# Attention and mixture-of-experts layer: input in four pieces with normalisation on ACT, and block rows scattered to token order during the expert blocks

## The chip, the cores and the metric

The kernel runs on one core of a Trainium2 chip. The metric is device time in microseconds (us) of one execution. Before the change it took 1010.26 us, the median of three runs (1009.93 to 1013.68). A core has a matrix engine (PE), a vector engine (DVE), a scalar engine (ACT), GpSimd (POOL) and SyncE (SP). DMAs are issued here by SP and POOL, and after the change by ACT too; 16 DMA engines carry them out.

## The reference

x is 4 x 1024 tokens of 128 values. Two steps follow each other.

- `x = x + attention(layernorm(x))`: 16 heads of 8 values, keys and values through a latent of 64, rotary positions, and a mask by pages of 32 (a query sees its own page and the earlier ones).
- `x = x + ffn(layernorm(x))`: a softmax router picks the 2 best of 8 experts for each token and weights them with their softmax values; an expert is `silu(x @ gate) * (x @ up) @ down` with 512 hidden values. A shared expert with 256 hidden values is added for each token.

```python
combine = (jax.nn.one_hot(topk_i, E, dtype=xt.dtype) * topk_w[..., None]).sum(axis=1)
a = jax.nn.silu(g) * u
eo = jnp.einsum('enf,efd->end', a, down_k)
y = jnp.einsum('end,ne->nd', eo, combine)
shared = jax.nn.silu(xt @ sh_gate) * (xt @ sh_up) @ sh_down
return (y + shared).reshape(b, s, d)
```

All is computed in float32, but for the scores of attention, whose operands are split into three bf16 parts.

## The kernel before

Tokens lie in 32 tiles of 128 (`NT`), four tiles make a chunk (`NCH` = 8), eight a batch (`TB`). Each engine has its own program, and semaphores are the only order between them. The stages:

1. **Start** (0 to 91 us). SP loads x in two halves (L380, L381), then eleven small tensors (L386). DVE takes the statistics of all 32 tiles (L747), reorders columns of wq and wk (`permute`, L752, L758), and turns the statistics into mean and 1/deviation (`moments`); the root is ACT's (L607). Per chunk DVE normalises (L785), PE transposes (L1009), ACT copies (L594), PE projects (L1023 to L1032), DVE multiplies by cosine and sine (L806, L807), POOL adds (L541), and ACT, DVE and POOL split the sum into bf16 parts (L626, L794, L599, L533). SP stores the parts of a chunk (L408). After chunk 1 it issues the 36 loads of the first three head groups (L420), and only then stores chunk 2.
2. **Attention** (91 to 532 us), which the change does not touch.
3. **Second normalisation and routing** (532 to 599 us). DVE normalises a chunk (L874), POOL copies it to `xn2_all` (L568), PE computes the router's products, DVE picks two experts and counts. Each of the 8192 pairs of token and expert gets a place in `x_scr`: an expert's pairs lie together, padded to blocks of 128, so there are at most 71 blocks (`NBLK`). The softmax weights go to `top_w`.
4. **Scatter** (599 to 682 us). POOL issues 64 indirect DMAs (L577), one for each tile and choice. Beside them the shared expert runs.
5. **Blocks** (682 to 916 us). For each block m: a load (`block_in`, L486), a transpose on PE (L1216, the turn) and its copy on ACT (L692), gate and up on PE (L1223, L1224), silu on ACT (L698), the product on DVE (L969), four transposes (L1229), a copy on DVE (L973), down on PE (L1237), the output's copy on ACT (`block_y`, L703), a store to `y_scr` (`block_out`, L490). The expert's number is read into a register of PE (L1210) once for gate and up and once for down.
6. **End** (916 to 1009 us). POOL gathers both outputs of each token with 64 indirect DMAs (L585). DVE multiplies by the weight and adds (L996), SP stores the result (L514).

What sets the order in the blocks is that each program goes slot by slot. PE's slot m is:

```python
def slot(m, par, lap):
    block_hidden(m, par)
    if not (isinstance(m, int) and m + 1 >= NBLK):
        block_turn(m + 1, 1 - par, lap + par)
    if not (isinstance(m, int) and m < 2):
        block_down(m - 2, par)
    if not (isinstance(m, int) and m < 1):
        block_act_turn(m - 1, 1 - par)
```

SP's slot m waits until block m is turned, loads block m + 2 into one of two buffers `xb`, and then stores the output of m - 2. Slots 2 and up run in a hardware loop of two blocks.

## Time and profile before

| | us |
|---|---|
| median of three runs | 1010.26 |
| the profiled execution | 1011.12 |
| its span, first to last instruction | 1009.2 |
| PE busy | 734.4 (73%) |
| DVE busy | 610.4 (60%) |
| ACT busy | 467.5 (46%) |
| POOL busy | 224.6 (22%) |

The shares are means over stages in which different engines lead. The page's second part cuts the span into 40 slices of 25.2 us, with a digit for each engine (9 is 90% or more busy), the TensorE clock that was granted, and what the DMA engines moved:

```profile
PE   1872598888888888888885759508999999992000
DVE  4794889999999999999806663202444444441122
ACT  1342177777777777777772314202333333330000
POOL 1574111111111111111100127770000000004775
PEclk9996599999999999999998569858999999996555
DMA  6124102222222212222110001111111111111322
```

Slices 0 to 3 are the start, 4 to 20 attention, 24 to 26 the scatter, 27 to 35 the blocks, 36 to 39 the end.

### The profile page before, as it was taken

The page shows a single profiled execution, that of the slowest core. Times are in us where ns is not written, and L with a number is a line of the kernel's source. Part 1 is how long each engine was busy: PE and PEld are TensorE (multiplying, and loading weights), DVE is VectorE, ACT ScalarE, POOL GpSimd, SP SyncE. Part 2 cuts the span into 40 slices and gives each one's busy share as a digit, 9 for nine tenths or more (in the row PEclk, how much of TensorE's full clock was granted, in tenths as well). Part 3 has the DMA queues.
Part 4 walks back from the last instruction along what each step waited for, and adds up shares of the span by engine and source line. Part 5 has one row for each costly group of instructions (what it writes and reads, how often), then busy time and mean ns, then how long its engine had stood idle before and what let it go on. Part 6 is the DMA issues. An engine that isn't in the chain of part 4 may idle for free.

```text
span 1009.2 us, 16255 instructions
## 1 busy us (share of the span) xinstructions
PE 734.4 (73%) x4993; PEld 358.8 (36%) x4994; DVE 610.4 (60%) x1063; ACT 467.5 (46%) x952; POOL 224.6 (22%) x303
## 2 busy tenths in 40 slices
PE   1872598888888888888885759508999999992000
PEld 0430122222222222222224735304666666661000
DVE  4794889999999999999806663202444444441122
ACT  1342177777777777777772314202333333330000
POOL 1574111111111111111100127770000000004775
PEclk9996599999999999999998569858999999996555
DMA  6124102222222212222110001111111111111322
GB/s 173 38 92 154 63 2 67 66 67 67 66 67 67 66 51 63 67 66 67 35 33 0 1 11 52 52 52 32 41 42 40 41 42 42 42 39 36 82 71 70
DMA packets 61278, 56.15 MB, mean 56 GB/s; under 512 B 9069, under 2 KB 52261, under 8 KB 61228
## 3 DMA queue, kind: packets, MB, share of 16 engines
q1 hardware_dynamic: 57132, 47.10, 15.9%
q0 software_dynamic: 4096, 8.40, 2.9%
q8 instruction: 29, 0.48, 0.2%
q14 instruction: 21, 0.17, 0.1%
HBM read 33.19 MB, written 22.34 MB: 55 GB/s over the span
## 4 chain that ended last, share of the span: by engine, by line
PE 44%; DVE 25%; POOL 14%; issue 9%; ACT 4%; DMA 3%; POOLq 0%; DVEq 0%; SPq 0%; ACTq 0%
DVE mx L822 19%; PE ps L1094 8%; PE ps L1223 6%; PE ps L1237 6%; PE ps L1224 6%; POOL arena L585 6%; POOL x_scr L577 6%; PE ps L1080 5%; ACT arena L639 3%; PE ps L1048 3%; PE ps L1229 3%; PE ps L1065 2%; POOL w_arena L541 2%; DMA k_scr<-arena 1%; POOL arena L533 1%
## 5 line engine op out<-in xcount | busy, mean ns | idle before, releaser
L822 DVE TENSOR_REDUCE mx<-ps 128x2 f32<-128x1024 f32 (+3 forms) x352 | 341.2, 1024 | 25.9 <-PE ps L1048 25.7
L639 ACT ACTIVATE arena<-ps 128x512 f32<-128x512 f32 x576 | 300.2, 605 | 78.3 <-PE ps L1080 76.7
L1048 PE MATMUL ps<-arena 48*128 48x512 bf16 (+4 forms) x768 | 165.0, 344 | 42.4 <-DVE mx L822 28.1
L1080 PE MATMUL ps<-arena 51*128 51x512 bf16 (+4 forms) x768 | 177.8, 331 | 21.0 <-ACT arena L639 18.9
L1094 PE MATMUL ps<-arena,v_all 128*9 128x512 f32 (+3 forms) x1536 | 155.6, 492 | 10.1 <-ACT arena L639 10.0
L585 POOL DMA_INDIRECT arena<-y_scr,place_u x64 | 64.8, 1012 | 257.5 <-DMA y_scr<-arena 238.3
L969 DVE TENSOR_TENSOR arena<-arena,ps 128x512 f32<-128x512 f32 x71 | 48.8, 687 | 121.2 <-PE ps L1224 121.2
L1080 PEld LDWEIGHTS ps<-arena 63*128 63x128 bf16 (+1 forms) x768 | 51.5, 95 | 133.9 <-ACT arena L639 110.6
L552 POOL CAST m_part<-m_neg 16x128 bf16<-16x128 f32 x32 | 8.9, 280 | 352.9 <-DVE m_neg L832 352.9
L973 DVE COPY arena<-ps 128x512 f32<-128x512 f32 x71 | 49.1, 691 | 48.7 <-PE ps L1229 48.7
L1048 PEld LDWEIGHTS ps<-arena 63*128 63x128 bf16 (+1 forms) x768 | 49.1, 95 | 82.0 <-DVE mx L822 59.0
L698 ACT ACTIVATE arena<-ps 128x512 f32<-128x512 f32 x71 | 42.4, 597 | 75.5 <-PE ps L1223 75.5
L1237 PEld LDWEIGHTS ps<-w_arena,arena 128*128 128x128 f32 x568 | 69.1, 192 | 22.3 <-issue 22.3
L1237 PE MATMUL ps<-w_arena,arena 128*128 x568 | 75.2, 275 | 1.8 <-DVE arena L973 1.8
L1223 PE MATMUL ps<-w_arena,arena 128*128 x142 | 75.6, 614 | 1.1 <-ACT arena L692 1.0
L1224 PE MATMUL ps<-w_arena,arena 128*128 x142 | 73.4, 599 | 0.0
L577 POOL DMA_INDIRECT x_scr<-arena,place_u x64 | 62.5, 977 | 41.3 <-issue 41.3
L996 DVE SCALAR_TENSOR_TENSOR x_all<-arena,top_w,x_all 128x128 f32<-128x128 f32 x64 | 17.5, 345 | 74.4 <-DMA arena<-y_scr,place_u 74.4
L1094 PEld LDWEIGHTS ps<-arena,v_all 128*9 128x9 f32 x1536 | 26.1, 89 | 66.0 <-issue 44.9
L692 ACT ACTIVATE arena<-ps 128x128 f32<-128x128 f32 x71 | 19.7, 277 | 64.2 <-PE ps L1216 64.2
L1216 PE MATMUL ps<-ident,arena 128*128 128x128 f32 x71 | 19.7, 277 | 37.5 <-DMA arena<-x_scr 37.5
L703 ACT ACTIVATE arena<-ps 128x128 f32<-128x128 f32 x71 | 19.7, 277 | 50.7 <-PE ps L1237 50.7
(141 smaller groups left out, 757.3 us busy)
## 6 DMA issues: line engine op xcount, KB each, us to landing
arena<-x_scr SPq DMA_DIRECT2D x71, 64.0 KB, 1.8
y_scr<-arena SPq DMA_DIRECT2D x71, 64.0 KB, 1.5
x_scr<-zero_sb SPq DMA_DIRECT2D x5, 768.0 KB, 8.0
q_scr<-arena SPq DMA_DIRECT2D x8, 384.0 KB, 3.4
k_scr<-arena SPq DMA_DIRECT2D x8, 384.0 KB, 3.9
arena<-q_scr SPq DMA_DIRECT2D x32, 96.0 KB
arena<-k_scr SPq DMA_DIRECT2D x32, 96.0 KB
arena<-q_scr SPq DMA_DIRECT2D x32, 64.0 KB
```

The lines of the kernel that those rows point to most:

```text
L577: pool.indirect_dma_start(x_scr, bass.IndirectOffsetOnAxis(ap=place_u[i][:, t:t + 1], axis=0), xn2_all[:, t], None, bounds_check=PLACES - ...
L585: pool.indirect_dma_start(y_got[:, i, t], None, y_scr, bass.IndirectOffsetOnAxis(ap=place_u[i][:, t:t + 1], axis=0), bounds_check=PLACES - ...
L639: act.activation(prob[:, rr % 3, j:j + len(prs), 0:w], ps[4 + n % 3][:, 0:len(prs) * w].rearrange("p (j t) -> p j t", t=w), ACT.Exp, scale ...
L822: ins = dve.tensor_reduce(dst[:, :, r:r + n_r, qt % TC], two[:, :, at:at + n_r * w].rearrange("p h (a w) -> p h a w", w=w), AX.X, ALU.max)
L969: dve.tensor_tensor(b_act[:, par], b_silu[:, par], ps[3 + par][:], ALU.mult).then_inc(s_ba, 1)
L973: dve.tensor_copy(b_act_t[:, par], ps[5 + par][:]).then_inc(s_bc, 1)
L1048: ins = pe.matmul(banks[:, 2 * (n % 2) + h, at:at + w], q_op[i % 3][HALF_ROWS * h:HALF_ROWS * h + rows, r, qt * P:qt * P + P], k_op[i % 3] ...
L1080: ins = pe.matmul(ps[4 + n % 3][:, a * w + at:a * w + at + sw], k_op[i % 3][HALF_ROWS * h:HALF_ROWS * h + rows, pr, kt * P:kt * P + P], q_ ...
L1094: ins = pe.matmul(o_ps[32 * j:32 * j + D + 1, W - w:W], v_all[:, i, kt, j * (D + 1):(j + 1) * (D + 1)], prob[:, rr % 3, j, at:at + w], sta ...
L1223: pe.matmul(ps[1 + par][:], xb_t[:, par], wg_sb[:, e], start=True, stop=True).then_inc(s_bg, 1)
L1224: pe.matmul(ps[3 + par][:], xb_t[:, par], wu_sb[:, e], start=True, stop=True).then_inc(s_bu, 1)
L1237: ins = pe.matmul(ps[7][:, 0:E], b_act_t[:, par, c * P:c * P + P], wd_sb[:, e, c], start=(c == 0), stop=(c == F // P - 1))
```

## The change

**The start.** x comes in four pieces, one for each batch, each with a semaphore of its own. Five small tensors and the two tables of cosine and sine are now loaded on ACT's queue; the other four small tensors are loaded by SP behind the constant rows. DVE computes mean and deviation for the first batch, reorders the weights, and then does the same for the other three batches together. The normalisation is `x * rstd + shift` on ACT (`shift` = -mean * rstd): chunks 0 and 1 ahead of the loop, chunk n + 2 at the end of iteration n.

**The rows.** A row of `x_scr` has 130 values, not 128: the token, the row's place in `y_scr` (choice * 4096 + token), and its softmax weight. POOL builds both copies of each token in `rows`; an unused row carries the place 1e6. `y_scr` is in token order.

**The blocks.** All loops are unrolled. There are four buffers `xb`. SP loads block m when the output of m - 4 has been made (`s_by`) and its places have been read (`s_bi`). POOL turns the places of a block into integers and scatters its 128 output rows; places past the end are skipped. ACT multiplies the output by the row's weight in the copy that it makes anyway.

**The end.** When all scatters have landed, SP issues 16 plain loads, two for each chunk, and DVE adds them with one instruction for each chunk and choice.

The core of the diff:

```diff
-    x_scr = nc.dram_tensor("x_scr", (PLACES, E), F32).ap()
-    y_scr = nc.dram_tensor("y_scr", (PLACES, E), F32).ap()
+    x_scr = nc.dram_tensor("x_scr", (PLACES, ROW), F32).ap()
+    y_scr = nc.dram_tensor("y_scr", (TOP * B * T, E), F32).ap()
...
-            sp.dma_start(x_all[:, 0:NT // 2], x_v[:, 0:NT // 2]).then_inc(s_x, 16)
-            sp.dma_start(x_all[:, NT // 2:NT], x_v[:, NT // 2:NT]).then_inc(s_x, 16)
-            small = [(ident[:], eye), (wdn_sb, w_down), (wk_up_sb[0:L], wk_up), (wv_up_sb[0:L], wv_up), (wq_sb, wq),
-                     (cos_sb, cos_t), (sin_sb, sin_t), (wo_sb[:], wo), (gw_row[:], gate_w), (before_sb[:], before),
-                     (count_sb[:], count_t)]
-            for dst, src in small:
-                sp.dma_start(dst, src).then_inc(s_w, 16)
+            for b in range(B):
+                sp.dma_start(x_all[:, b * TB:b * TB + TB], x_v[:, b * TB:b * TB + TB]).then_inc(s_x[b], 16)
...
+            for dst, src in ((wo_sb[:], wo), (gw_row[:], gate_w), (before_sb[:], before), (count_sb[:], count_t)):
+                sp.dma_start(dst, src).then_inc(s_w2, 16)
...
-            def block_in(m, par):
-                sp.dma_start(xb[:, par], x_scr[bass.ds(m * P, P), :]).then_inc(s_bl[par], 16)
-            def block_out(m, par):
-                sp.wait_ge(s_by, m + 2)
-                sp.dma_start(y_scr[bass.ds(m * P, P), :], yb[:, par]).then_inc(s_bo[par], 16)
             sp.wait_ge(s_xs, 16 * TOP * NT)
+            for m in range(NBLK):
+                if m >= 4:
+                    sp.wait_ge(s_by, m - 3)
+                    sp.wait_ge(s_bi, m - 3)
+                sp.dma_start(xb[:, m % 4], x_scr[m * P:m * P + P, :]).then_inc(s_bl[m % 4], 16)
+            y_v = y_scr.rearrange("(i n p) e -> i p n e", i=TOP, p=P)
             for par in range(2):
-                sp.sem_inc(s_bo[par], 1)
-                block_in(par, par)
-            def slot(m, par):
-                sp.wait_ge(s_bx, m + 1)
-                block_in(m + 2, par)
-                if not (isinstance(m, int) and m < 2):
-                    block_out(m - 2, par)
+                sp.wait_ge(s_bo[par], 16 * ((NBLK + 1 - par) // 2))
             for n in range(NCH):
-                sp.wait_ge(s_c2, TC * (n + 1))
+                for i in range(TOP):
+                    sp.dma_start(y_got[:, i, n * TC:n * TC + TC], y_v[i, :, n * TC:n * TC + TC]).then_inc(s_yg[n], 16)
+            for n in range(NCH):
+                sp.wait_ge(s_c2, n + 1)
                 sp.dma_start(out_v[:, n * TC:n * TC + TC], x_all[:, n * TC:n * TC + TC]).then_inc(s_out, 16)
...
+            for n in range(NCH):
+                pool.wait_ge(s_xn2, n + 1)
+                if n == 0:
+                    pool.iota(rows[:, :, E], pattern=[[P, TOP * NT]], base=0, channel_multiplier=1,
+                              allow_small_or_imprecise_dtypes=True).then_inc(s_ri, 1)
+                src = xn2[:, n % 2].rearrange("p (t e) -> p t e", e=E)
+                pool.tensor_copy(rows[:, n * TC:n * TC + TC, 0:E], src)
+                pool.tensor_copy(rows[:, NT + n * TC:NT + n * TC + TC, 0:E], src).then_inc(s_xk, 1)
             pool.wait_ge(s_xk, NCH)
...
             for t in range(NT):
                 for i in range(TOP):
                     pool.indirect_dma_start(x_scr, bass.IndirectOffsetOnAxis(ap=place_u[i][:, t:t + 1], axis=0),
-                                            xn2_all[:, t], None, bounds_check=PLACES - 1).then_inc(s_xs, 16)
-            for par in range(2):
-                pool.wait_ge(s_bo[par], 16 * ((NBLK + 1 - par) // 2) + 1)
-            for t in range(NT):
-                for i in range(TOP):
-                    pool.indirect_dma_start(y_got[:, i, t], None, y_scr,
-                                            bass.IndirectOffsetOnAxis(ap=place_u[i][:, t:t + 1], axis=0),
-                                            bounds_check=PLACES - 1).then_inc(s_yg[t // TC], 16)
+                                            rows[:, i * NT + t], None, bounds_check=PLACES - 1).then_inc(s_xs, 16)
+            def block_indices(m):
+                pool.wait_ge(s_bl[m % 4], 16 * (m // 4 + 1))
+                if m >= 4:
+                    pool.wait_ge(s_bo[m % 2], 16 * ((m - 4) // 2 + 1))
+                pool.tensor_copy(idx_u[:, m % 4:m % 4 + 1], xb[:, m % 4, E:E + 1]).then_inc(s_bi, 1)
+            block_indices(0)
+            for m in range(NBLK):
+                if m + 1 < NBLK:
+                    block_indices(m + 1)
+                pool.wait_ge(s_bi, m + 1)
+                pool.wait_ge(s_by, m + 1)
+                pool.indirect_dma_start(y_scr, bass.IndirectOffsetOnAxis(ap=idx_u[:, m % 4:m % 4 + 1], axis=0),
+                                        yb[:, m % 2], None, bounds_check=TOP * B * T - 1,
+                                        oob_is_err=False).then_inc(s_bo[m % 2], 16)
...
+            for dst, src in ((ident[:], eye), (wdn_sb, w_down), (wk_up_sb[0:L], wk_up), (wv_up_sb[0:L], wv_up),
+                             (wq_sb, wq)):
+                act.dma_start(dst, src).then_inc(s_w, 16)
+            act.dma_start(cos_sb, cos_t).then_inc(s_cs, 16)
+            act.dma_start(sin_sb, sin_t).then_inc(s_cs, 16)
+            def normalise(n):
+                act.wait_ge(s_mo, 1 if n < 2 else 2)
+                if n >= 2:
+                    act.wait_ge(s_xtp, n - 1)
+                for t in range(TC):
+                    k = n * TC + t
+                    ins = act.activation(xn[:, n % 2, t * P:t * P + P], x_all[:, k], ACT.Identity,
+                                         bias=shift[:, k:k + 1], scale=rstd[:, k:k + 1])
+                ins.then_inc(s_xn, 1)
...
-            act.wait_ge(s_d1, 6)
-            act.activation(rstd[:], var[:], ACT.Sqrt).then_inc(s_a1, 1)
+            for k, part in enumerate((slice(0, TB), slice(TB, NT))):
+                act.wait_ge(s_var, k + 1)
+                act.activation(rstd[:, part], var[:, part], ACT.Sqrt).then_inc(s_a1, 1)
+                if k == 0:
+                    normalise(0)
+                    normalise(1)
...
+                if n + 2 < NCH:
+                    normalise(n + 2)
...
+            def block_y(m):
+                act.wait_ge(s_bd, m + 1)
+                if m >= 2:
+                    act.wait_ge(s_bo[m % 2], 16 * (m // 2))
+                act.activation(yb[:, m % 2], ps[7][:, 0:E], ACT.Copy, scale=xb[:, m % 4, E + 1:E + 2]).then_inc(s_by, 1)
+            block_t(0)
+            for m in range(NBLK):
                 act.wait_ge(s_bg, m + 1)
+                if m >= 2:
                     act.wait_ge(s_ba, m - 1)
+                act.activation(b_silu[:, m % 2], ps[1 + m % 2], ACT.Silu).then_inc(s_bs, 1)
+                if m + 1 < NBLK:
+                    block_t(m + 1)
+                if m >= 2:
+                    block_y(m - 2)
...
+            def scale_and_shift(part, turn):
+                dve.wait_ge(s_a1, turn)
+                chain(dve.reciprocal(rstd[:, part], rstd[:, part]))
+                dve.scalar_tensor_tensor(shift[:, part], mean[:, part], -0.5, rstd[:, part], ALU.mult,
+                                         ALU.mult).then_inc(s_mo, 1)
+            first, later, all_ = slice(0, TB), slice(TB, NT), slice(0, NT)
+            stats(0)
+            dve.wait_ge(s_st, 1)
+            moments(first)
+            dve.wait_ge(s_w, 16 * 5)
             permute(wq_sb, wq_p, wq_s)
+            scale_and_shift(first, 1)
             dve.wait_ge(s_wdc, 2)
             permute(wk_sb, wk_p, wk_s)
+            for b in range(1, B):
+                stats(b)
+            dve.wait_ge(s_st, B)
+            moments(later)
+            scale_and_shift(later, 2)
+            dve.wait_ge(s_cs, 32)
...
+            def block_turn(m):
+                pe.wait_ge(s_bl[m % 4], 16 * (m // 4 + 1))
+                if m >= 1:
                     pe.wait_ge(s_bt, m)
-                pe.transpose(ps[0][:, 0:P], xb[:, par], ident[:]).then_inc(s_bx, 1)
...
+            pe.wait_ge(s_sa, NCH + 1)
+            pe.wait_ge(s_be, 1)
+            block_turn(0)
+            for m in range(NBLK):
                 e = expert(m)
                 pe.wait_ge(s_bt, m + 1)
+                if m >= 2:
                     pe.wait_ge(s_ba, m - 1)
+                pe.matmul(ps[1 + m % 2], xb_t[:, m % 2], wg_sb[:, e], start=True, stop=True).then_inc(s_bg, 1)
+                pe.matmul(ps[3 + m % 2], xb_t[:, m % 2], wu_sb[:, e], start=True, stop=True).then_inc(s_bu, 1)
+                if m + 1 < NBLK:
+                    block_turn(m + 1)
+                if m >= 2:
+                    block_down(m - 2, expert(m - 2))
+                if m >= 1:
+                    block_act_turn(m - 1)
...
+            def add_first(n):
+                dve.wait_ge(s_yg[n], 16 * TOP)
+                dve.tensor_tensor(x_all[:, n * TC:n * TC + TC], y_got[:, 0, n * TC:n * TC + TC],
+                                  x_all[:, n * TC:n * TC + TC], ALU.add).then_inc(s_c1, 1)
             dve.wait_ge(s_sa, NCH + 1)
+            add_first(0)
             for n in range(NCH):
-                dve.wait_ge(s_yg[n], 16 * TOP * TC)
...
+                if n + 1 < NCH:
+                    add_first(n + 1)
+                dve.wait_ge(s_c1, n + 1)
+                dve.tensor_tensor(x_all[:, n * TC:n * TC + TC], y_got[:, 1, n * TC:n * TC + TC],
+                                  x_all[:, n * TC:n * TC + TC], ALU.add).then_inc(s_c2, 1)
```

Three places show what stands where. The rows are the program of an engine; in brackets are the semaphores that a row waits for.

SP in the blocks, before. L486 loads a block's rows, L490 stores an output; the first three slots and the hardware loop stand here:

```order
L486 DMA arena<-x_scr 128x128 [waits tokens_scattered]
L486 DMA arena<-x_scr 128x128
L486 DMA arena<-x_scr 128x128 [waits block_turned] x3
L490 DMA y_scr<-arena 128x128 [waits block_out_copied]
L506 UNCONDITIONAL_BRANCH
L506 ISA
L486 ISA [waits block_turned]
L486 DMA arena<-x_scr 128x128
L489 REGISTER_ALU
L490 ISA [waits block_out_copied]
L490 DMA y_scr<-arena 128x128
```

And now (L501 loads a block, L509 loads y, L512 stores the result):

```order
L501 DMA arena<-x_scr 128x130 [waits tokens_scattered]
L501 DMA arena<-x_scr 128x130 x3
L501 DMA arena<-x_scr 128x130 [waits block_indices_ready,block_out_copied] x67
L509 DMA arena<-y_scr 128x4x128 [waits block_scattered1,block_scattered0]
L509 DMA arena<-y_scr 128x4x128 x15
L512 DMA out_dram<-x_all 128x4x128 [waits second_expert_added] x8
```

The stores have left SP's queue, and a load waits for the output of an earlier block where it waited for a turn.

PE in the middle of a slot, before: up (L1224), the turn of the next block (L1216), the expert's number into a register (L1210), down (L1237):

```order
L1223 ISA [waits block_act,block_t_ready]
L1223 MATMUL ps<-w_arena,arena 128x512
L1224 ISA
L1224 MATMUL ps<-w_arena,arena 128x512
L1213 ISA
L1216 MATMUL ps<-ident,arena 128x128 [waits block_t_ready,block_loaded0]
L1210 ISA
L1210 TENSOR_LOAD b_exp
L1210 ISA x2
L1237 ISA [waits block_out_copied,block_act_t_ready]
L1237 MATMUL ps<-w_arena,arena 128x128
```

And now (L1268 up, L1242 the turn, L1236 the register, L1255 down):

```order
L1267 ISA [waits block_act,block_t_ready]
L1267 MATMUL ps<-w_arena,arena 128x512
L1268 ISA
L1268 MATMUL ps<-w_arena,arena 128x512
L1242 MATMUL ps<-ident,arena 128x128 [waits block_t_ready,block_loaded3]
L1236 TENSOR_LOAD b_exp
L1236 ISA x2
L1255 ISA [waits block_out_copied,block_act_t_ready]
L1255 MATMUL ps<-w_arena,v_all 128x128
```

PE's order is the same, but for the address instructions that the hardware loop needed. The output (`yb`) and the hidden values have moved from `arena` to `v_all`.

DVE from the first reciprocal on, before (L776 mean, L785 normalisation, L806 and L807 the products of chunk 0):

```order
L775 RECIPROCAL rstd<-rstd 128x32 [waits act_step,dve_step]
L776 TENSOR_SCALAR mean<-mean 128x32 [waits dve_step]
L785 TENSOR_SCALAR w_arena<-x_all,mean,rstd 128x128 [waits dve_step]
L785 TENSOR_SCALAR w_arena<-x_all,mean,rstd 128x128 x7
L806 TENSOR_TENSOR w_arena<-ps,w_arena 128x512 [waits q_projected]
```

And now (L776, L782 the permutation of wk, L772 statistics, L786 the first step of the moments):

```order
L796 RECIPROCAL rstd<-rstd 128x8 [waits act_step]
L797 SCALAR_TENSOR_TENSOR shift<-mean,rstd 128x8 [waits dve_step]
L776 COPY w_arena<-w_arena 128x128 [waits w_down_products_copied]
L782 COPY w_arena<-w_arena 128x4x4 x8
L772 BN_STATS st<-x_all 128x6 [waits x_loaded1]
L772 BN_STATS st<-x_all 128x6 x7
L772 BN_STATS st<-x_all 128x6 [waits x_loaded2]
L772 BN_STATS st<-x_all 128x6 x7
L772 BN_STATS st<-x_all 128x6 [waits x_loaded3]
L772 BN_STATS st<-x_all 128x6 x7
L786 TENSOR_TENSOR mean<-st 128x24 [waits stats_done]
```

The normalisation has left DVE. The statistics of three batches stand behind both permutations, ahead of the products of chunk 0.

## Rows read from the trace of the kernel before

In rows of the trace, PEld is the loading of PE's weights ahead of a product, and names ending in q (SPq, PEldq) are instructions of an engine's sequencer. "[0.29 <-issue]" is idle time of the engine before the row and what ended it.

**Rows 1.** The page's part 4, the chain of waits, by line.

```profile
DVE mx L822 19%; PE ps L1094 8%; PE ps L1223 6%; PE ps L1237 6%; PE ps L1224 6%; POOL arena L585 6%; POOL x_scr L577 6%; PE ps L1080 5%; ACT arena L639 3%; PE ps L1048 3%; PE ps L1229 3%; PE ps L1065 2%; POOL w_arena L541 2%; DMA k_scr<-arena 1%; POOL arena L533 1%
```

**Rows 2.** Stretches: start:end, us, busy us of each engine, PEclk, DMA share, GB/s.

```profile
3.00:9.00 6.00, 0.00 (x0) 0.00 (x0) 0.00 (x0) 0.00 (x0) 1.97 (x3) 1.00 1.02 296
...
40.00:76.00 36.00, 27.40 (x102) 14.29 (x101) 36.00 (x50) 17.15 (x44) 26.63 (x20) 1.00 0.26 92
...
555.00:583.00 28.00, 20.87 (x96) 19.80 (x96) 18.93 (x134) 9.97 (x17) 4.97 (x8) 0.50 0.00 1
...
690.00:906.00 216.00, 215.89 (x1150) 146.60 (x1149) 93.65 (x136) 78.00 (x203) 0.00 (x0) 1.00 0.14 40
...
916.00:1009.20 93.20, 0.00 (x0) 0.00 (x0) 17.53 (x64) 0.19 (x1) 64.80 (x64) 0.51 0.25 68
```

**Rows 3.** Order of time, blocks: start, us, engine line op out<-in xcount [idle before].

```profile
696.36 0.14 PEld L1216 LDWEIGHTS ps<-ident,arena 128*128 128x128 f32 x1 [0.24 <-issue]
...
791.79 0.14 PEld L1216 LDWEIGHTS ps<-ident,arena 128*128 128x128 f32 x1 [0.24 <-issue]
...
792.22 0.97 PEld L1237 LDWEIGHTS ps<-w_arena,arena 128*128 128x128 f32 x8 [0.29 <-issue]
...
793.42 0.28 ACT L703 ACTIVATE arena<-ps 128x128 f32<-128x128 f32 x1 [0.62 <-PE ps L1237]
...
793.88 0.34 SPq L490 DMA_DIRECT2D y_scr<-arena  x1
...
906.29 0.14 PEld L1216 LDWEIGHTS ps<-ident,arena 128*128 128x128 f32 x1 [0.24 <-issue]
```

**Rows 4.** Order of time, the first block's load and its turn.

```profile
681.67 9.96 SPq L486 DMA_DIRECT2D arena<-x_scr  x5
...
683.52 0.18 PEld L1216 LDWEIGHTS ps<-ident,arena 128*128 128x128 f32 x1 [37.67 <-issue]
```

**Rows 5.** Instructions of line 486 (loads of blocks), 780 to 800 us, time to landing.

```profile
DMA to landing us min/median/max: 1.7/1.8/1.9
```

**Rows 6.** One line's instructions on PE's sequencer: ns min/median/max, first and last start.

```profile
L1210 PEldq TENSOR_LOAD <-b_exp x1: 297/297/297, 790.6 to 790.6; - x1
...
L1237 PEldq FUSED_REGOPS  x1: 60/60/60, 791.4 to 791.4; - x1
```

**Rows 7.** The same, at the blocked transpose and behind it, 566 to 568 us.

```profile
L1154 PEld LDWEIGHTS ps<-ident,arena x1: 184/184/184, 567.1 to 567.1; 128*128 128x128 f32 x1
...
L1160 PEldq EVENT_SEMAPHORE  x1: 51/51/51, 567.1 to 567.1; - x1
```

**Rows 8.** Order of time, the first 91 us.

```profile
11.17 6.28 DVE L747 BATCH_NORM_STATS2 st<-x_all 128x6 f32<-128x128 f32 x32 [9.75 <-DMA x_all<-in_L_attn_x_dram]
...
15.55 0.13 PEld L1012 LDWEIGHTS ps<-ident,w_arena 128*64 128x64 f32 x1 [15.21 <-DMA count_sb<-in_count_t_dram]
...
18.05 1.28 ACT L607 ACT_TABLE_LOAD   x1
...
24.49 2.08 PE L1023 MATMUL ps<-w_arena 128*128 128x512 f32 x2 [0.75 <-ACT w_arena L594]
...
40.46 2.81 DVE L785 TENSOR_SCALAR w_arena<-x_all,mean,rstd 128x128 f32<-128x128 f32 x4
...
50.20 0.36 SPq L408 DMA_DIRECT2D k_scr<-arena  x1
...
90.94 1.15 ACT L626 ACTIVATE arena<-w_arena 128x512 bf16<-128x512 f32 x2 [11.57 <-DMA k_scr<-arena]
```

**Rows 9.** The chain of waits in order of time, 905 to 1009 us.

```profile
916.22 1.54 DMA y_scr<-arena
```

**Rows 10.** Order of time, the first gather.

```profile
918.62 1.05 POOL L585 DMA_INDIRECT arena<-y_scr,place_u  x1 [238.31 <-DMA y_scr<-arena]
```

**Rows 11.** Instructions of line 577 (scatter to blocks), time to landing.

```profile
DMA to landing us min/median/max: 2.2/2.2/2.5
```

**Rows 12.** DMA issues, 470 to 530 us: queue, op, xcount, KB each, us to landing.

```profile
x_scr<-zero_sb SPq DMA_DIRECT2D x2, 768.0 KB, 4.1
```

241 lines of the change are left out of this document (89 added, 152 removed).

## Prediction

> **What bounds the kernel now.** I read the chain of waits first, then the stretches of the span, then the instructions in order of time at the four places that the change touches. The chain [rows 1] has three parts: attention, where DVE's row maxima (L822) lead; the expert blocks, where only PE lines stand; and GpSimd's two lists of 64 indirect DMAs (L577, L585). The stretches [rows 2] say how tight each is. From 40 to 76 us DVE is busy 36.00 of 36.00 us. From 690 to 906 us PE is busy 215.89 of 216.00 us, so a block costs what PE needs for it, and all else there is hidden. From 916.0 us to the end PE, ACT and SyncE's loads rest; only GpSimd's gathers and a few adds run, and the DMA engines are at 0.25. The change goes at the last of these stretches, and at the first 90 us. It leaves attention as it is.
>
> A block's cycle: the turn of block 4 starts at 696.36 and that of block 70 at 906.29 [rows 3], so (906.29 - 696.36) / 66 = 3.18 us each.
>
> **Part 1, the start.** The table: PE begins its first product when all eleven small tensors are in (15.55) and projects chunk 0 at 24.49 [rows 8]. In the changed kernel only five small tensors are waited for, and ScalarE's queue issues them beside x. The DMA engines move 296 GB/s there [rows 2]; a quarter of x and the five tensors are 0.8 MB, 2.7 us, and five issues of about 0.5 us on an unoccupied queue end near 3.4. With 1.8 us to land [rows 5] that puts PE's first product at about 6 (5 to 10, if the 3.4 MB of x, weights and the two tables are served more evenly). From there DVE and ACT run one after the other: to the end of the second table load 3.8 (15.55 to 18.05 + 1.28) [rows 8], root, reciprocal and shift 0.8, the second permutation 1.0, 24 statistics at 6.28 / 32 = 0.20 each, 4.7 [rows 8], six short steps 1.4, the second root 0.3 (it stands ahead of the first PSUM copy in ACT's program), the copy 0.6: 12.6. Projection starts at 18.6, 5.9 us earlier; the last quarter of x is in by 13.5 and wanted at 14.8. If the first product is at 10, the gain is 1.9.
>
> Then DVE has no normalisation in the chunks. Most of this relief is lost: ACT stops at 90.94 after waiting 11.57 us for a store of k [rows 8], because SyncE issues 36 loads between the stores of chunk 1 and those of chunk 2. What counts is when chunk 1 is stored (50.20). Ahead of it DVE drops the 2.81 us at 40.46 [rows 8], but must then wait for PE's products of chunk 2, so I count 1.5. The start gives 5.9 + 1.5 = **7.4** (3 to 9). The normalisations on ACT, four of about 0.28 (the duration of an ACT row on 128x128) [rows 3], lie in ACT's idle time: it is busy 17.15 of 36 [rows 2].
>
> **Part 2, the middle.** GpSimd copies each half of the normalised tokens twice and makes an index row first, while DVE's next normalisation waits for the copy. That is about 0.6 us more at two places, later hidden behind routing: **+0.6** (0 to 2). The 64 scatters to blocks have rows of 520 B, not 512; GpSimd issues one each 1.28 us whatever the row, and this list sets the stage. Nothing.
>
> **Part 3, the blocks.** Here I see the price of the change. Before, the load for block m+2 is issued when block m is turned, two slots ahead, and any latency up to 6 us is free. Now a row's weight comes with the row, so its buffer is held until ACT has scaled the block's output, and with four buffers the load of m waits for the output of m - 4. PE runs slot by slot: in slot m - 2 it does turn(m - 1), down(m - 4); in slot m - 1 turn(m), down(m - 3). So there is a ring of one slot: turn, down, output, load, next turn. Its length:
> - Turn to the first weights of down. Before it is 0.43 (791.79 to 792.22) [rows 3], because PE's sequencer ran ahead: the register load of the expert for this down starts at 790.6, before the turn's own weights at 791.79 [rows 3, 6]. From that register load to the down's first address instruction 0.8 us pass (790.6 to 791.4), and 0.1 more to the weights. A sequencer that waits for the turn cannot run ahead: at 567.1 a transpose blocked on DVE starts, and the sequencer's next instruction starts at the same 567.1, not earlier [rows 7]. So turn to down becomes about 0.05 + 0.92 = 0.97.
> - Down's weights to the end of the output on ACT: 792.22 to 793.42 + 0.28, 1.48 [rows 3].
> - Output to the issue of the load: 0.18 in the loop of before (793.70 to 793.88) [rows 3]; in straight code with two waits about 0.10.
> - Issue to PE: 681.67 to 683.52 = 1.85 [rows 4], and 1.7 to 1.9 to landing in the loop [rows 5].
>
> Sum 4.40. To it come rows of 520 B and the scatter's packets beside the load: no row shows either. Nothing from below; 0.3 from above (a whole transfer of 64 KB at 290 GB/s is 0.23). I take 0.05, near the low end, since the DMA share is 0.14 [rows 2]. **4.45** against 3.18 gives 1.27, and 67 blocks load under this rule: **+85** (4.30 to 4.75: +75 to +105). PE then has 1.27 us of idle time a block, about 71% busy; the granted clock at 76% busy was 1.00 [rows 2].
>
> The Trainium skill, "DMA: Bandwidth & Descriptors", section on how a descriptor splits into AXI transactions, says that a descriptor which doesn't start at a 256-byte boundary fetches bytes it does not use. Rows of 520 B mostly don't. The trace has no such rows to compare; with 16 beats of 32 B for an aligned row of 512 B and up to 24 for a row of 520 B that starts off the boundary, the load's 0.23 us of data would grow by up to 0.12, an estimate from that page, and the time would be 67 x 0.12 = 8 us above the sum, about 1030.
>
> The scatter itself hides: 64 issues of this kind land 2.2 us after their start [rows 11], GpSimd has one cast and one issue a block, and its output buffer is wanted again only two periods (8.9) later. The output buffers' own wait is therefore free.
>
> **Part 4, the end.** Before: the last output is done at 916.2, the end is 1009.2: 93.0. After: GpSimd needs about 0.85 from semaphore to start (landing 916.22 + 1.54 = 917.76, start 918.62) [rows 9, 10] and 2.2 to land [rows 11], 3.1. Then 4.19 MB of y are loaded and 2.10 MB of output stored through one queue. The clearing of 768 KB, also in rows of 512 B, takes 4.1 us [rows 12], 2.7 of it at 290 GB/s and 1.4 fixed. So 1.4 + 6.29 / 0.29 = 21.7, together 23.1, plus 0.4 to the end: 26.6. DVE's 16 adds of 0.7 lie beside it. **-66.4** (-70 if loads and stores overlap fully, -58 if loads run at 200 GB/s).
>
> **Sum.** -7.4 + 0.6 + 85 - 66.4 = +11.8. The profiled execution took 1011.12 with a span of 1009.2; the median is 1010.26. Counted as a difference: 1010.26 + 11.8 = **1022**.
>
> **Rivals.**
> 1. (The other side: faster.) The ring closes, but without the sequencer's part (turn to down 0.11, as when PE ran ahead). Then 0.11 + 1.48 + 0.10 + 1.85 = 3.54, +0.36 x 67 = +24, total 1010.3 - 7.4 + 0.6 + 24 - 66.4 = **961**. For it: the register load is short (0.30). Against it: [rows 7], where nothing went ahead. 12%. It decides from the point at which a block takes under 4.2.
> 2. The four buffers hide the load: 3.18 a block, **937**. It needs a load that arrives within 0.6 us of the output; it takes 1.85 [rows 4]. 3%.
> 3. The ring is shorter by little things (landing 1.7, issue 0.05, no cost of rows): 4.25, +72, and **1009**, no change. 17%.
> 4. Slower still: the load lands late beside the scatter's packets (issue to PE 2.3), or the granted clock falls in the gaps to 0.50, the lower level of 1.2 GHz, as from 555 to 583 us [rows 2], where PE came from a thinly busy stretch. 0.45 x 67 = 30 more: **1052**. 8%. Against the clock: the row of 40 to 76 us. Were all blocks at the lower level, down alone would add 0.9.
>
> **Chances.** The forecast with its own range (4.30 to 4.65 a block, 1012 to 1035) has 60%, rival 3 with the ground between them 17%, rivals 1, 2 and 4 have 12, 3 and 8%. What timing can tell from no change is about 0.5%, 5 us. Slower by over 0.5% (above 1015.3) is 56 of the forecast's 60 and rival 4, 0.64; within it the other 4 and 13 of rival 3, 0.17; faster rivals 1 and 2 and the rest of rival 3 (with a good start and end), 0.19. The range of 1000 to 1045 leaves out 15% below and 5% above.
>
> **What would show it.** Right: in the blocks the turn's weights wait for the DMA into the arena, near 1.2 us a block, SyncE waits for ACT's output, PE is at about 72% between 700 and 980, and down's weights start 0.9 to 1.0 after the turn's. The last block ends near 994, the end takes about 27 with DMA near full, and ACT's long wait ends near 83. Wrong: turns that don't wait, or a period under 4.2. That would take the whole of part 3 with it. A start that gives nothing, or an end of 40, would move the time up by 8 or 13.

## The result and the profile after

| | before | changed |
|---|---|---|
| median of the timed runs | 1010.1 us (1009.9 to 1013.7) | 1022.4 us (1016.6 to 1025.5) |
| ratio, 95% interval | | 1.0109 (1.0083 to 1.0135) |
| span of the profiled execution | 1009.2 us | 1020.1 us |
| PE's projection of chunk 0 starts | 24.49 | 21.31 |
| ACT's long wait for a store of k ends | 90.94 | 84.80 |
| first load of a block issued | 681.67 | 674.33 |
| last block output done on ACT | 916.19 | 994.10 |
| from the first load to that output | 234.5 | 319.8 |
| from that output to the end of the span | 93.0 | 26.0 |

The kernel became 1.1% slower: 7.3 us were gained ahead of the blocks and 67.0 at the end, and 85.2 were lost in the blocks. The three make the +10.9 by which the spans differ.

The chain of waits (the page's part 4, shares of the span by line) names the new bound. In [rows 1] the block stage held PE lines alone; now the load of a block's rows (the DMA into the arena) has 12% of the span, and GpSimd's gathers are gone.

```profile
DVE mx L846 18%; DMA arena<-x_scr 12%; PE ps L1119 8%; PE ps L1255 8%; POOL x_scr L582 6%; PE ps L1105 4%; ACT arena L674 3%; PE ps L1073 3%; ACT v_all L733 2%; PE ps L1242 2%; SPq L431 2%; PE ps L1090 2%; DMA k_scr<-arena 2%; PE ps L1267 1%; SPq L509 1%
```

The stretches, to be read beside [rows 2] (start:end, length, busy us of PE, PE's weight loads, DVE, ACT and POOL, granted clock, DMA share, GB/s). DVE is relieved in the start, PE is no longer full in the blocks, and the DMA engines are at 0.66 in the last row, which still has 9 us of blocks in it, where the end had 0.25 before; from 997.0 us on they are at 1.00.

```profile
40.00:76.00 36.00, 25.80 (x100) 14.48 (x100) 24.49 (x31) 23.19 (x61) 28.13 (x22) 0.97 0.32 109
...
690.00:980.00 290.00, 239.28 (x1105) 142.08 (x1105) 89.80 (x131) 80.90 (x196) 76.26 (x130) 0.99 0.11 30
985.00:1020.00 35.00, 6.93 (x46) 5.27 (x44) 13.11 (x20) 2.07 (x5) 4.30 (x6) 0.65 0.66 182
```

One turn of the ring in order of time, the counterpart of [rows 3] (start, us, instruction, idle time before it and what ended it):

```profile
820.66 0.14 PEld L1242 LDWEIGHTS ps<-ident,arena 128*128 128x128 f32 x1 [1.06 <-DMA arena<-x_scr]
...
821.51 0.97 PEld L1255 LDWEIGHTS ps<-w_arena,v_all 128*128 128x128 f32 x8 [0.71 <-issue]
...
822.71 0.37 ACT L733 ACTIVATE v_all<-ps,arena 128x128 f32<-128x128 f32 x1 [1.40 <-PE ps L1255]
...
823.10 4.67 SPq L501 DMA_DIRECT2D arena<-x_scr  x2
...
824.86 0.14 PEld L1242 LDWEIGHTS ps<-ident,arena 128*128 128x128 f32 x1 [0.86 <-DMA arena<-x_scr]
```

Turn 820.66, down's weights 0.85 later, output done at 823.08, the next load issued at 823.10, its rows turned at 824.86. Nothing in this chain overlaps anything else of it. The period shown, 4.20, is one of the shorter ones; the medians of all stand below. The waits from 690 to 980 us say the same for all blocks (total us, times, longest):

```profile
PEld ps L1242 <- DMA arena<-x_scr: 68.0, 64, 2.6
...
PEld ps L1255 <- issue: 47.4, 65, 0.9
```

The first is the wait for the load, the second the time in which PE's sequencer reads the register behind the turn. The start and the end in order of time, beside [rows 8] and [rows 9, 10]:

```profile
9.23 0.13 PEld L1037 LDWEIGHTS ps<-ident,w_arena 128*64 128x64 f32 x1 [9.23 <-DMA w_arena<-in_L_attn_wq_dram]
...
13.70 3.19 ACT L617 ACTIVATE w_arena<-x_all,shift,rstd 128x128 f32<-128x128 f32 x8 [0.47 <-DVE shift L797]
...
20.55 0.22 ACT L637 ACTIVATE rstd<-var 128x24 f32<-128x24 f32 x1 [3.66 <-DVE var L791]
20.68 0.58 ACT L623 ACTIVATE w_arena<-ps 128x512 f32<-128x512 f32 x1
...
21.31 2.08 PE L1048 MATMUL ps<-w_arena 128*128 128x512 f32 x2 [4.73 <-ACT w_arena L623]
...
44.94 0.36 SPq L419 DMA_DIRECT2D k_scr<-arena  x1
...
84.80 1.15 ACT L659 ACTIVATE arena<-w_arena 128x512 bf16<-128x512 f32 x2 [15.78 <-DMA k_scr<-arena]
...
993.73 0.37 ACT L733 ACTIVATE v_all<-ps,arena 128x128 f32<-128x128 f32 x1 [2.11 <-PE ps L1255]
...
997.04 12.39 SPq L509 DMA_DIRECT2D arena<-y_scr  x16
...
1009.48 6.67 SPq L512 DMA_DIRECT2D out_dram<-x_all  x8
```

### The profile page after: what moved, and what is told of

The parts are those of the page before. It is cut to its first block, busy times and chain, and to the rows that moved or that the text cites. A ratio compares the mean times of both kernels' runs of the same rounds, so it can differ in the third digit from the quotient of the medians.

```text
span 1020.1 us, 15381 instructions
## 1 busy us (share of the span) xinstructions
PE 764.3 (75%) x4993; PEld 360.7 (35%) x4993; DVE 589.0 (58%) x992; ACT 486.2 (48%) x985; POOL 246.8 (24%) x392
## 4 chain that ended last, share of the span: by engine, by line
PE 34%; DVE 24%; DMA 15%; issue 10%; ACT 7%; POOL 6%; SPq 3%; DVEq 0%; ACTq 0%; POOLq 0%
DVE mx L846 18%; DMA arena<-x_scr 12%; PE ps L1119 8%; PE ps L1255 8%; POOL x_scr L582 6%; PE ps L1105 4%; ACT arena L674 3%; PE ps L1073 3%; ACT v_all L733 2%; PE ps L1242 2%; SPq L431 2%; PE ps L1090 2%; DMA k_scr<-arena 2%; PE ps L1267 1%; SPq L509 1%
## 5 line engine op out<-in xcount | busy, mean ns | idle before, releaser
L846 DVE TENSOR_REDUCE mx<-ps 128x2 f32<-128x1024 f32 (+3 forms) x352 | 341.2, 1024 | 25.5 <-PE ps L1073 25.3
L674 ACT ACTIVATE arena<-ps 128x512 f32<-128x512 f32 x576 | 300.2, 604 | 76.2 <-PE ps L1105 74.6
L999 DVE COPY v_all<-ps 128x512 f32<-128x512 f32 x71 | 49.1, 691 | 133.9 <-PE ps L1247 133.9
L598 POOL DMA_INDIRECT y_scr<-v_all,idx_u x71 | 69.3, 976 | 235.9 <-ACT v_all L733 227.7
L1004 DVE TENSOR_TENSOR v_all<-v_all,ps 128x512 f32<-128x512 f32 x71 | 48.8, 688 | 121.4 <-PE ps L1268 121.4
L1255 PE MATMUL ps<-w_arena,v_all 128*128 x568 | 82.7, 289 | 37.7 <-issue 35.9
L1255 PEld LDWEIGHTS ps<-w_arena,v_all 128*128 128x128 f32 x568 | 69.7, 193 | 51.8 <-issue 51.8
L1267 PE MATMUL ps<-w_arena,arena 128*128 x142 | 75.5, 614 | 1.0 <-ACT arena L727 1.0
L740 ACT ACTIVATE v_all<-ps 128x512 f32<-128x512 f32 x71 | 42.4, 597 | 70.5 <-PE ps L1267 70.5
L733 ACT ACTIVATE v_all<-ps,arena 128x128 f32<-128x128 f32 x71 | 26.1, 368 | 101.4 <-PE ps L1255 101.4
L1268 PE MATMUL ps<-w_arena,arena 128*128 x142 | 73.6, 600 | 0.0
L727 ACT ACTIVATE arena<-ps 128x128 f32<-128x128 f32 x71 | 19.7, 278 | 97.5 <-PE ps L1242 97.5
L1242 PE MATMUL ps<-ident,arena 128*128 128x128 f32 x71 | 23.3, 328 | 53.7 <-DMA arena<-x_scr 50.8
L1242 PEld LDWEIGHTS ps<-ident,arena 128*128 128x128 f32 x71 | 10.0, 141 | 109.2 <-DMA arena<-x_scr 70.0
```

The source lines that it names most:

```text
L598: pool.indirect_dma_start(y_scr, bass.IndirectOffsetOnAxis(ap=idx_u[:, m % 4:m % 4 + 1], axis=0), yb[:, m % 2], None, bounds_check=TOP * B ...
L674: act.activation(prob[:, rr % 3, j:j + len(prs), 0:w], ps[4 + n % 3][:, 0:len(prs) * w].rearrange("p (j t) -> p j t", t=w), ACT.Exp, scale ...
L846: ins = dve.tensor_reduce(dst[:, :, r:r + n_r, qt % TC], two[:, :, at:at + n_r * w].rearrange("p h (a w) -> p h a w", w=w), AX.X, ALU.max)
L999: dve.tensor_copy(b_act_t[:, m % 2], ps[5 + m % 2]).then_inc(s_bc, 1)
L1242: pe.transpose(ps[0][:, 0:P], xb[:, m % 4, 0:E], ident[:]).then_inc(s_bx, 1)
L1255: ins = pe.matmul(ps[7][:, 0:E], b_act_t[:, m % 2, c * P:c * P + P], wd_sb[:, e, c], start=(c == 0), stop=(c == F // P - 1))
```

## The experiments

**The ring opened in three ways.** Eight and five buffers are the same edit with another number; `xb` lies in `v_all` there, since the arena is full.

```diff
-        xb = view(4 * ROW, (4, ROW))
+        xb = view(8 * ROW, (8, ROW), of=spare)
...
-                if m >= 4:
-                    sp.wait_ge(s_by, m - 3)
-                    sp.wait_ge(s_bi, m - 3)
+                if m >= 8:
+                    sp.wait_ge(s_by, m - 7)
+                    sp.wait_ge(s_bi, m - 7)
```

> Eight buffers for the block's rows instead of four (they lie where the attention's values lay), nothing else. Ring theory (the load of block m waits for the output of block m - 4, so turn, down, output, load and next turn form a ring of one slot, 4.46 us measured): the load is issued four slots earlier, the ring is gone, a block costs what PE needs, 3.18 us as before the change. 1022.4 - 67 x 1.27 = 937 us (930 to 943). Rival A, the scatter's or the 520-byte rows' traffic makes each load slow: more buffers hide only latency, so if throughput is the limit the period stays above 4.2 and the time above 1005. Rival B, the unrolled code of PE is itself slower (a register load in each block, no cover): period 3.5 to 3.9, 958 to 985 us.

> Five buffers instead of four. Ring theory: the load of block m now waits for the output of m - 5, one slot earlier, so the same 4.4 us of turn, down, output and load spread over two slots, 2.2 us a slot, under PE's 3.18: the same time as with eight buffers, 937 us (930 to 945). If instead each further buffer only takes a bit away (waits that come late now and then, a load of 3 us and more), five lie between: 945 to 990 us.

The third leaves four buffers and takes the row weight out of them early:

```diff
+                pool.tensor_copy(w_of[:, m % 4:m % 4 + 1], xb[:, m % 4, E + 1:E + 2])
                 pool.tensor_copy(idx_u[:, m % 4:m % 4 + 1], xb[:, m % 4, E:E + 1]).then_inc(s_bi, 1)
...
-                    sp.wait_ge(s_by, m - 3)
+                    sp.wait_ge(s_bx, m - 3)
...
-                act.activation(yb[:, m % 2], ps[7][:, 0:E], ACT.Copy, scale=xb[:, m % 4, E + 1:E + 2])
+                act.wait_ge(s_bi, m + 1)
+                act.activation(yb[:, m % 2], ps[7][:, 0:E], ACT.Copy, scale=w_of[:, m % 4:m % 4 + 1])
```

> Four buffers as in the changed kernel, but GpSimd copies the row weight out beside the index, and the load waits for the turn of block m - 4 and for these copies instead of for the output. Ring theory: what closes the ring is that the weight keeps the buffer until the output is scaled; the copies of m - 4 are done three slots ahead of the turn of m, so 937 us (930 to 945) with four buffers, at the price of 71 small GpSimd copies of 0.2 us that nobody waits for. Rival: four buffers are too few whatever holds them, or GpSimd's list (cast, copy, scatter of 1.0 us) becomes the bound: 980 us and more.

Measured: 936.8 us with eight (ratio to before 0.926, 0.924 to 0.929), 935.9 with five (0.925, 0.923 to 0.928), 936.0 copied out (0.925, 0.922 to 0.928). All three meet the 937 worked out from PE's 3.18 us a block. The nearest rival was the 945 to 990 us for five buffers, 9 us away; the others are missed by 20 us or more. PE is full again; the row of the stretch is from the kernel with five buffers:

```profile
690.00:900.00 210.00, 210.00 (x1135) 143.47 (x1134) 91.95 (x134) 82.41 (x200) 77.38 (x132) 1.00 0.15 42
```

So the loss in the blocks is the ring alone: neither the unrolled code of PE, nor GpSimd's list, nor the traffic keeps PE from its pace. One buffer more is as good as four more, as it must be if the same 4.4 us are spread over two slots. And four are enough once the output no longer holds them.

**The sequencer's part of the ring.** The expert of down is read ahead of the turn, four buffers as in the changed kernel.

```diff
+                e_down = expert(m - 2) if m >= 2 else None
                 if m + 1 < NBLK:
                     block_turn(m + 1)
                 if m >= 2:
-                    block_down(m - 2, expert(m - 2))
+                    block_down(m - 2, e_down)
```

> Four buffers as in the changed kernel; in PE's program the register load of the expert for down stands ahead of the turn instead of behind it. Ring theory with a sequencer's part: from the turn's weights to down's weights 0.85 to 1.0 us passed, now about 0.1 to 0.2, and the ring shortens by 0.75 to 0.85: period 3.65, 1022.4 - 67 x 0.8 = 969 us (962 to 976). Rival: the 0.9 us are not the register load but PE starting again after a wait, or the DMA sets the ring alone: 1010 to 1022 us.

Measured: 977.8 us (0.967, 0.963 to 0.971), 1.8 us above the range. In order of time:

```profile
784.60 0.14 PEld L1242 LDWEIGHTS ps<-ident,arena 128*128 128x128 f32 x1 [0.86 <-DMA arena<-x_scr]
...
784.81 0.97 PEld L1255 LDWEIGHTS ps<-w_arena,v_all 128*128 128x128 f32 x8
...
786.01 0.37 ACT L733 ACTIVATE v_all<-ps,arena 128x128 f32<-128x128 f32 x1 [0.77 <-PE ps L1255]
...
788.20 0.14 PEld L1242 LDWEIGHTS ps<-ident,arena 128*128 128x128 f32 x1 [0.90 <-DMA arena<-x_scr]
```

Turn to down is 0.21 and the period 3.60: the register read was 0.65 to 0.8 us of the ring. From the first load to the last output the profiled execution took 272.3 us instead of 319.8: 47.5 less, 0.71 a block. The mechanism is shown. The expected 0.8 a block was too much: the median period fell by 0.70, from 4.34 to 3.64, and late ones (below) raise the mean to 3.74.

**What the traffic costs.** First without the scatters of the blocks (all but two are left out, and the end loads rows of `x_scr` in place of the outputs, so the result is not y), then with rows that start 1024 bytes apart, on boundaries.

```diff
                 pool.wait_ge(s_by, m + 1)
+                if m >= 2:
+                    continue
                 pool.indirect_dma_start(y_scr, ...
```

> Leaves out 69 of the 71 scatters of block outputs (GpSimd still casts the indices and waits for the outputs), and the last loads read the cleared and filled block rows instead of the outputs; four buffers as in the changed kernel. What it tells: whether the scatter's packets lengthen the ring. Theory: the ring's load takes 1.8 us from issue to PE with or without them, and the scatter costs nothing: 1022 less up to 2. Open between: 8 of 67 loads take 0.7 to 1.6 us longer than the rest in the changed kernel's trace, together about 7.7 us; if the scatter's packets cause these, the period's mean falls from 4.46 to its median of 4.33 and the time to about 1014. Rival (contention is a main part of the price): 0.3 us a block and more, 1002 us or less.

```diff
-    x_scr = nc.dram_tensor("x_scr", (PLACES, ROW), F32).ap()
+    x_scr = nc.dram_tensor("x_scr", (PLACES, 2 * E), F32).ap()
...
-                sp.dma_start(xb[:, m % 4], x_scr[m * P:m * P + P, :])
+                sp.dma_start(xb[:, m % 4], x_scr[m * P:m * P + P, 0:ROW])
```

> The rows for the blocks lie 1024 bytes apart instead of 520 (still 520 bytes are cleared, scattered and loaded of each); four buffers. The rule on descriptors that do not start at a 256-byte boundary would make the load 0.12 us shorter in each of 67 rings: 1022.4 - 8 = 1014 us. Theory (the load is nearly all latency, its data 0.23 us): no gain, 1020 to 1024 us, issue to next turn 1.75 to 1.85 as in the changed kernel.

Measured: 1022.2 us without the scatters (ratio 1.0115, 1.0091 to 1.0139), 1023.8 with the wider rows (1.0138, 1.0106 to 1.0169). The totals show no gain, but they also hold what has nothing to do with the ring: the profiled execution without scatters has an end of 23.5 us instead of 26.0, and a first load 4.6 us later. So the blocks are to be read by themselves. From the first load to the last output they take 318.5 us without the scatters and 321.8 with the wider rows, against 319.8. The median period is 4.31 in both, against 4.34, so each is worth 0.03 us a block, 2 us in all, at most. The median load takes 1.8 us in both. Late loads don't come from either: 8 periods were over 4.6 us again without the scatters, and 12 with the wider rows.

**The start alone, and two things in it.** The changed start was put into the kernel before, with its old blocks and end (its diff is the part of the change above that concerns `s_x`, `s_w`, `s_w2`, `s_cs`, `normalise`, `moments` and `scale_and_shift`).

> The kernel before with the changed start alone (x in four pieces, five attention weights on ACT's queue, normalisation on ACT, four later tensors at the end of SP's start list); blocks and end as before. Theory: ACT's long wait for a store of k ends at 84.8 instead of 90.9, and all behind it moves by that: 1010.3 - 6.1 = 1004.2 us (1002.5 to 1005.5). Rival: the start's gain is lost in attention by ACT's normalisations, and the 7.3 us by which the first block load comes earlier in the changed kernel come from elsewhere: 1008 to 1011 us.

Measured: 1002.7 us (ratio 0.9928, 0.9904 to 0.9952). 1004.2 was expected, and ACT's wait ends at 84.61, as in the changed kernel. The interval is 5 to 10 us of gain, so the start's gain is real and reaches the end.

Next, with five buffers, ACT's copy of chunk 0 ahead of the second root:

```diff
                 if k == 0:
                     normalise(0)
                     normalise(1)
-            act.wait_ge(s_vone, 1)
-            turn(0)
+                    act.wait_ge(s_vone, 1)
+                    turn(0)
```

> Five buffers, and in ACT's program the copy of chunk 0's turned tokens (L623) stands ahead of the second square root instead of behind it. Theory: at the start projection waits for that copy, which waits behind the root for the last 24 statistics (20.55 us). With it ahead, projection starts near 17.3 instead of 21.3, but DVE has its statistics and the shift until 21.3 and then begins chunk 0's rotation at once, where it now waits for the product until about 23.4: 2 us less at the start, and 936 - 2 = 934 us. Rival: the start's end is set by DVE alone, or the stall on the store of k takes it up: 936 us.

Measured: 933.8 us (0.9236, 0.9207 to 0.9264), against 935.9 with five buffers alone. Two microseconds are not resolved by these intervals. The trace shows the step: projection starts at 17.52 instead of 21.30, and ACT's long wait ends at 80.23 instead of 84.96. The six executions fall into two groups: three of 929.7 to 931.5 us with a mean granted clock of 0.912 to 0.913, and three of 936.0 to 937.6 with 0.904. Those of five buffers alone, 933.4 to 936.4, all had 0.913. At the same clock the step is thus worth about 5 us, as in the trace.

Then x held back until the five weights are there:

```diff
             for b in range(B):
+                if b == 1:
+                    sp.wait_ge(s_w, 16 * 5)
                 sp.dma_start(x_all[:, b * TB:b * TB + TB], x_v[:, b * TB:b * TB + TB]).then_inc(s_x[b], 16)
```

> Five buffers and the copy of the turned tokens ahead of the second root, and SP issues the second to fourth piece of x only when the five attention weights have landed. Theory of the start's shortfall: the weights share the DMA engines evenly with x and land at 9.2 us instead of the 6 of the forecast; with x held back they land near 6 (5.5 to 7), projection starts 2.5 to 3 us earlier (near 15), the last piece of x lands near 13, when its statistics are wanted, and the start's end comes 1 to 2.5 us earlier: 933.8 - 2 = 932 us. Rival: the landing at 9.2 is ACT's five issues and their own latency, and x held back only delays the statistics: 935 to 938 us.

Measured: **929.4 us (0.9191, 0.9166 to 0.9216)**, the fastest kernel of the study, 8% under the kernel before and 9% under the changed one. The intervals of this run and of the one before it still touch, at 0.921. PE starts at 6.11 instead of 9.23, and the last small weight, issued by ACT at the same moment as before, lands after 3.0 us instead of 6.0. The DMA issues of the first 20 us in the changed kernel (queue, KB each, us to landing), then of the first 6.5 us in this one:

```profile
w_arena<-in_L_attn_wq_dram ACTq DMA_DIRECT2D x1, 64.0 KB, 6.0
...
w_arena<-in_L_attn_w_down_dram ACTq DMA_DIRECT2D x1, 32.0 KB, 5.7
```

```profile
w_arena<-in_L_attn_wq_dram ACTq DMA_DIRECT2D x1, 64.0 KB, 3.0
w_arena<-in_L_attn_w_down_dram ACTq DMA_DIRECT2D x1, 32.0 KB, 4.1
```

ACT's long wait ends at 77.11, 3.1 us earlier, where 1 to 2.5 were expected. The rival, that the landing is the issues and their own latency, is out: the issue of this weight did not move, and its landing did.

**The end.** Stores from ACT's queue, beside the loads of y, instead of behind them in SP's.

```diff
+            for n in range(NCH):
+                act.wait_ge(s_c2, n + 1)
+                act.dma_start(out_v[:, n * TC:n * TC + TC], x_all[:, n * TC:n * TC + TC]).then_inc(s_out, 16)
```

> Five buffers and the copy of the turned tokens ahead of the second root, and the eight stores of the output issued from ACT's queue, as soon as a chunk is added, instead of from SP's behind the sixteen loads of y. Theory: the end (26.0 us from the last block output to the end) is 3 us of scatter and 6.29 MB that move at 273 GB/s, so an earlier store only takes its share from the loads: 0 to 1.5 us less, 932 to 934 us. Rival: the SP queue holds the stores back for nothing (the first chunk is added 5 us before its store is issued): 4 us less, 930 us.

Measured: 933.7 us (0.9241, 0.9214 to 0.9267) against 933.8. The first store is issued 10.5 us after the last output instead of 15.4, and the end takes 26.9 us instead of 26.0. The queue was not what held the end: from 997.0 us on the DMA engines of the changed kernel are 1.00 busy, at 272 GB/s.

**The late loads.** From the turns' weight loads in the changed kernel's timeline (689.50 to 983.61, 66 periods, 4.46 us on average) the median period is 4.34 us; eight are over 4.6 and reach 5.98. Two runs add instructions that do nothing, 60 behind each load in SP's program and 24 ahead of each turn in PE's:

```diff
                 sp.dma_start(xb[:, m % 4], x_scr[m * P:m * P + P, :]).then_inc(s_bl[m % 4], 16)
+                for k in range(60):
+                    sp.wait_ge(s_xs, 16 * TOP * NT)
```

> The changed kernel (four buffers) with 60 waits that are already fulfilled behind each block load in SP's program, on an engine that is idle for 4 us there; nothing else. The changed kernel's blocks are straight code, and its trace has 12 packets of 16 KB in the instruction queue between 690 and 980 us, where the looped kernel before had one. Theory of the late loads: where such a packet shares a DMA engine with a block load, the load lands in 3.0 to 3.5 us instead of 1.8, and this is the source of the 8 periods over 4.6 us. 60 waits of 64 B are 3.8 KB a block, 16 packets more: 12 to 20 periods over 4.6 and 5 to 10 us more, 1027 to 1032. Rival (the late loads come from something else, the scatter, HBM): as many late periods as before and 1022 us. If the waits themselves hold SP's issue up, every period is longer, 4.5 and more in the median.

```diff
                 if m + 1 < NBLK:
+                    for k in range(24):
+                        pe.wait_ge(s_be, 1)
                     block_turn(m + 1)
```

> The changed kernel (four buffers) with 24 waits that are already fulfilled ahead of each block's turn in PE's program, where PE's sequencer waits 2 us for the load anyway; nothing else. In the run with 60 such waits on SP the 8 KB packets of the instruction queues rose from 6 to 21 and the 16 KB packets stayed at 12, and with them the late periods (7). Theory now: it is the 16 KB packets, which are PE's own code, that delay a load; 24 waits make PE's code about half as long again, so 17 to 20 of these packets between 690 and 980 us and 11 to 15 periods over 4.6 us, 3 to 7 us more, 1025 to 1030 us. Rival: the packets and the late periods only coincide (each falls near the end of a slot): 6 to 9 late periods, 1020 to 1024 us. If the waits don't fit into the 2 us, the median period rises above 4.4.

Measured: 1025.3 us with code on SP (1.0155, 1.0122 to 1.0187), 1042.0 with code on PE (1.0288, 1.0231 to 1.0344). The instruction queues bring pieces of the engines' programs. Between 690 and 980 us, in the changed kernel, with SP's and with PE's code (packets, MB, share; q8 has packets of 16 KB, q14 of 8 KB):

```profile
q8 instruction: 12, 0.20, 0.3%
q14 instruction: 6, 0.05, 0.1%
```

```profile
q8 instruction: 12, 0.20, 0.3%
q14 instruction: 21, 0.17, 0.2%
```

```profile
q8 instruction: 14, 0.23, 0.3%
q14 instruction: 6, 0.05, 0.1%
```

SP's code added small packets and no late periods (7 over 4.6); my expectation there was wrong. With PE's code neither side of my expectation (11 to 15 periods over 4.6 and 17 to 20 packets, or 6 to 9) was met: 28 periods were over 4.6, since the median itself rose to 4.57, and the time is 12 us above the range. The waits take PE's sequencer 0.11 us each and did not fit into its wait; that explains (4.57 - 4.34) x 67 = 15 of the 20 us. Periods more than 0.3 above the median went from 8 to 13. The packets of q8 rose less than expected, from 12 to 14 in this window, one in 4.2 blocks instead of 5.3. The total of this run decides nothing on the packets.

The packets can be read one by one. The DMA answer for 704.5 to 708.2 us in the changed kernel, a late period, and for 820 to 827, two ordinary ones:

```profile
q8 instruction: 1, 0.02, 1.9%
issues: line engine op xcount, KB each, median us to landing
arena<-x_scr SPq DMA_DIRECT2D x1, 65.0 KB, 3.0
y_scr<-v_all,idx_u POOLq DMA_INDIRECT x1, 2.4
```

```profile
q8 instruction: 1, 0.02, 1.0%
issues: line engine op xcount, KB each, median us to landing
arena<-x_scr SPq DMA_DIRECT2D x1, 65.0 KB, 1.7
```

Of the eight late periods, five have a q8 packet beside their load, and two more follow right behind such a one, with PE at a lower clock (below). But there are twelve packets, and seven did no harm.

What makes one harmful is when it starts. In the five late loads the packet starts 0.59 to 0.87 us after the load's issue; the other seven start 0.02 to 1.03 us ahead of an issue or over 3 us behind it. The packets of single rows show what happens: of the 128 rows of each of the five loads, 120 are in 1.4 to 1.6 us after the issue. The last eight, one sixteenth, come together, the first of them 0.02 to 0.08 us after the end of the 16 KB packet, the last at 2.3 to 2.7 us. Eight rows are what one of 16 DMA engines carries of 128, so the packet and the rows behind it stood on the same engine. The load of the eighth late period, issued at 881.01, has the same eight rows behind a packet of 8 KB. All six traces with four buffers agree (76 packets of 16 KB): 38 start 0.1 to 1.4 us after an issue, and there issue to turn is 2.2 to 3.5 us; 38 start at other times, and there it is 1.7 to 2.3. The number of late periods, 7 to 12 with the ring of the changed kernel, is then a matter of where the packets fall. No run takes the packets away, so this rests on the times in the traces and not on a change.

## Why the prediction was right, step by step

- **Start, -7.4 by forecast.** The total held in part by luck. PE's first product came at 9.23, not 6; projection at 21.31, so this part gave 3.2 instead of 5.9. The step behind the landing was right: 12.1 us from the first product to projection, forecast 12.6. What failed is the landing. I took 2.7 us of data and 1.8 of latency as if the five weights stood ahead of the last three quarters of x; they shared the DMA engines with them, and the run that holds x back has them at 6.11. I had named this case (5 to 10) and not weighed it. The second part, the store of chunk 1, gave 5.26 in all, 2.1 of it on top of the 3.2 (forecast 1.5). ACT's wait ended at 84.80, not near 83, which is 6.1 us gained; the 7.3 at the first load have 1.2 of the middle in them. The start alone gave 7.2 by the medians (5 to 10 by the interval), and 6.3 at the end of ACT's wait in its trace.
- **Middle, +0.6.** Not to be seen. From the end of ACT's wait to the first load the changed kernel took 1.2 us less than before, but this stretch differs from execution to execution: five and eight buffers have the same code up to there, and their first loads are at 674.54 and 680.16. With the granted clock of 500 to 550 us it goes hand in hand, 0.89 and 0.77 (rows of five, then of eight buffers):

```profile
500.00:550.00 50.00, 33.74 (x258) 18.62 (x253) 19.66 (x64) 25.33 (x48) 1.42 (x3) 0.89 0.07 17
```

```profile
500.00:550.00 50.00, 38.87 (x261) 18.67 (x249) 14.63 (x46) 24.65 (x45) 0.00 (x0) 0.77 0.07 17
```

  PE does the same work there at different mixes of its two levels, and some 5 us of one execution's span come from it, as in the two groups of executions above. A term of 0.6 read from two profiled executions means nothing beside that.
- **Blocks, +85.** Measured +85.2, and the ring is the one forecast. The medians of its links: turn to down 0.86 (forecast 0.97), down to the end of the output 1.57 (1.48), output to issue 0.03 (0.10), issue to turn 1.88 (1.85). That makes 4.34 for the median period (4.40), and the mean is 4.46 (4.45). The mechanism was right; that the mean agrees to 0.01 is luck, as errors of up to 0.11 in the links cancel, and what lifts the mean over the median was not in the sum. (The prediction gives 4.75 as the upper end of this range in one place and 4.65 in another; 4.46 lies in both.) That the sequencer doesn't run ahead of a blocked turn, read from [rows 7], carried the forecast past rival 1: the run with the early register read shows these 0.65 to 0.8 us a block, 45 us in all. The 0.05 for rows and scatter was wrong in kind: taking either away shortened the median period by 0.03 at most. The 0.12 a block between median and mean are the late loads behind instruction packets, which I did not foresee. And I missed that the scaled copy takes longer than the plain one: 368 ns against 278. The Trainium skill, "ScalarE: Activation LUTs", section "What ACT_TABLE_LOAD costs", says that each per-partition pointer operand adds about 93 ns to an ACTIVATE; the 90 ns here agree.
- **End, -66.4.** Measured -67.0 (26.0 us, forecast 26.6). The scatter landed 2.1 us after its start, and 6.29 MB took the 23 us from 997.04 on, 273 GB/s, where I had 290 and a fixed 1.4.
- **What was to show it.** The turn's waits are 1.06 us on average (forecast 1.2), down's weights come 0.86 behind in the median (0.9 to 1.0), the last block ended at 994.1 (994). One marker was wrong: PE is busy 82% in the blocks, not 72%. The weight load waits 1.06 us, but the last products of gate and up still run for most of it, so PE's own idle time before the turn is 0.2, and 0.5 more stand behind the turn, in the register read. In an ordinary block of before, products run into each other without a gap and PE is busy 3.18; here it is busy 239.28 us in 65 blocks, 3.68 each. A ratio of two periods is not a busy share.
- **Rival 4** happened in small, both halves. Some loads landed late (issue to turn up to 3.5 us), but beside instruction packets and not the scatter's, since they came without the scatters too. And the clock fell. Behind the late turn at 707.96 (idle 2.17) down's eight weight loads took 1.65 us instead of 0.97, and the granted clock of that stretch (second row) was 0.66, a mix of both levels; that period was 5.24. Over the stage it was 0.99.

```profile
703.00:708.00 5.00, 3.34 (x17) 2.05 (x17) 1.51 (x3) 1.06 (x3) 1.17 (x2) 1.00 0.14 38
708.00:713.00 5.00, 4.47 (x16) 3.49 (x17) 0.69 (x1) 0.68 (x3) 0.99 (x2) 0.66 0.06 13
```

- **The Trainium skill's rule on unaligned descriptors**, weighed in the prediction ("DMA: Bandwidth & Descriptors", section on how a descriptor splits into AXI transactions), would have given 8 us to aligned rows by the estimate made there. The run with rows on boundaries gave none in the total (1023.8 against 1022.4) and 0.03 us a block in the median period, 2 us in all. The measurement decides: for these loads of 65 KB alignment is of little weight.

## What to carry to other kernels

When a datum rides in a buffer with the rows it belongs to, ask who reads it last: that reader, not the first, now frees the buffer, and if the reader stands behind the refill's consumer in the same slot, the whole latency of the load enters the period. Walk the ring link by link, the register reads behind a blocked instruction included; one buffer more, or a copy of one column, was worth 86 us here. A change with a gain of 74 us and a loss of 85 looks like nothing in the total, so the parts are what to measure. And totals that differ by 5 us say little unless the executions had the same granted clock.

## What the runs showed of the hardware

- A block load that nobody hides passes on its tail, not its median: 1.8 us usually, 3.0 to 3.5 in some, and behind two of them a spell with the lower clock level in it (granted 0.66 and 0.72 over 5 us).
- Straight code brings instruction packets of 16 KB onto the same DMA engines as the data, 12 in 290 us here, where the looped blocks before had one in 216 us. One that starts 0.1 to 1.4 us after the issue of a block load holds up as many as eight of its 128 rows until it has landed itself, and the turn comes late (38 of 38 in six traces); at other times it did next to no harm.
- ACT's normalisation with two pointer operands (scale and bias) took 498 ns for 128x128 in a row of its own form (32 of them, 0.40 from one to the next), where I had taken the 0.28 of the plain copy. It lay in ACT's idle time.
- Fulfilled waits are not free in a sequencer: 24 on PE (0.11 us each) raised the median period from 4.34 to 4.57, and 60 on SP (0.06 each) to 4.40.
